# A fixed table for the order of TensorE's work in the steps of a causal attention

**Trace summary.** One profiled execution on the slowest core, in us unless ns is written; L12 is line 12 of the kernel. 1 busy time (PEld: TensorE's weight loads), 2 busy tenths in 40 slices (PEclk: granted clock), 3 DMA queues, 4 the chain that ended last, 5 costly groups with the idle time before them and its releaser, 6 DMA issues.

```text
span 628.7 us, 13345 instructions
## 1 busy us (share of the span) xinstructions
PE 570.0 (91%) x4840; PEld 350.9 (56%) x4840; DVE 442.2 (70%) x1263; ACT 408.6 (65%) x902; POOL 239.8 (38%) x470
## 2 busy tenths in 40 slices
PE   5898999999999898898897899999999999999974
PEld 2453343434343433323645777767778877778753
DVE  5779777777779779846437967648945767566575
ACT  4864766676666666776346787656667767767761
POOL 1354461414041334324012593965333353353422
PEclk8899999999999899988699999999999999999998
DMA  3341422263231320000000000000000000000000
GB/s 103 90 56 28 60 40 40 44 167 50 30 54 26 49 30 3 2 0 3 1 1 2 1 3 1 2 1 2 2 1 2 2 18 2 1 19 2 1 18 17
DMA packets 14565, 15.27 MB, mean 24 GB/s; under 512 B 2878, under 2 KB 10049, under 8 KB 14501
## 3 DMA queue, kind: packets, MB, share of 16 engines
q1 hardware_dynamic: 13951, 14.17, 12.2%
q10 hardware_dynamic: 550, 0.26, 0.1%
HBM read 3.67 MB, written 1.05 MB: 8 GB/s over the span
## 4 chain that ended last, share of the span: by engine, by line
PE 62%; DVE 21%; ACT 9%; issue 4%; POOL 2%; DMA 1%; SPq 0%; POOLq 0%; DVEq 0%; ACTq 0%
PE PS L1658 10%; DVE neg L959 9%; PE PS L1614 8%; PE PS L1768 7%; PE PS L1637 5%; PE PS L1790 5%; PE PS L1837 4%; PE PS L1805 4%; PE PS L1764 4%; PE PS L1846 3%; PE PS L1828 2%; ACT pr L1477 2%; PE PS L1617 2%; DVE sums L1183 1%; ACT probs L1397 1%
## 5 line engine op out<-in xcount | busy, mean ns | idle before, releaser
L1397 ACT ACTIVATE probs<-PS 128x512 f32<-128x512 f32 (+1 forms) x304 | 159.3, 583 | 97.7 <-PE PS L1637 94.6
L959 DVE TENSOR_REDUCE neg<-PS 128x1 f32<-128x640 f32 (+7 forms) x176 | 173.0, 1026 | 46.6 <-PE PS L1617 45.8
L749 POOL TENSOR_SCALAR_AFFINE_SELECT probs<-probs 128x128 f32<-128x128 f32 (+2 forms) x176 | 59.9, 344 | 138.1 <-ACT probs L1397 134.4
L1614 PE MATMUL PS<-kst,qst 72*128 72x512 bf16 (+3 forms) x384 | 98.3, 332 | 10.2 <-DVE neg L959 7.0
L1637 PE MATMUL PS<-qst,kst 75*128 75x512 bf16 (+3 forms) x384 | 100.8, 332 | 6.9 <-ACT probs L1397 4.8
L1477 ACT ACTIVATE pr<-pr,nmin 128x160 f32<-128x160 f32 x256 | 88.1, 419 | 24.8 <-DVE nmin L1171 24.8
L1171 DVE CUSTOM_DVE_ANT_0 pr<-PS,masks 128x160 f32<-128x160 f32 x256 | 65.1, 319 | 25.4 <-PE PS L1790 25.1
L1658 PE MATMUL PS<-probs,va 128*9 128x512 f32 (+3 forms) x768 | 77.0, 521 | 0.0
L1183 DVE TENSOR_REDUCE sums<-pr 128x6 f32<-128x960 f32 (+1 forms) x48 | 49.9, 1040 | 37.2 <-ACT pr L1477 36.4
L1637 PEld LDWEIGHTS PS<-qst,kst 75*128 75x128 bf16 x384 | 32.8, 99 | 48.7 <-ACT probs L1397 23.7
L1614 PEld LDWEIGHTS PS<-kst,qst 72*128 72x128 bf16 x384 | 31.8, 98 | 49.1 <-DVE neg L959 27.8
(11 more groups left out here) (212 smaller groups left out, 867.5 us busy)
## 6 DMA issues: line engine op xcount, KB each, us to landing
qst<-parts SPq DMA_DIRECT2D x63, 64.0 KB
kst<-parts SPq DMA_DIRECT2D x63, 64.0 KB
out_dram<-xs SPq DMA_DIRECT2D x3, 256.0 KB, 2.2
qst<-partsr SPq DMA_DIRECT2D x6, 96.0 KB
kst<-partsr SPq DMA_DIRECT2D x6, 96.0 KB
xs<-in_L_attn_a_x_dram SPq DMA_DIRECT2D x2, 256.0 KB, 4.1
xs<-in_L_attn_a_x_dram SPq DMA_DIRECT2D x1, 512.0 KB, 6.3
wk<-in_L_attn_b_w_k_dram SPq DMA_DIRECT2D x1, 512.0 KB, 5.8
```

Source lines behind the costliest of these rows:

```text
L959: dve.tensor_reduce(neg[:, q % 2, h0:h0 + nh, t], src, X, ALU.max, negate=True).then_inc(max_drained, 1)
L1397: act.activation(probs[:, at % PROB_SLOTS, 0:nh * wide], PS[:, SCORE_BANK[q, u], 0:nh * wide], ACT.Exp).then_inc(exped, 1)
L1614: mm = pe.matmul(PS[:, bank, at:at + ws], qst[i][0:ROWS, h, P * t:P * (t + 1)], kst[i][0:ROWS, h, s0:s0 + ws], start=True, stop=not last_p ...
```

**Starting point.**

| | before |
|---|---|
| median of 3 runs | 635.59 us |
| profiled execution, its own time | 630.62 us |
| profiled execution, span of the trace | 628.7 us |
| TensorE busy | 570.0 us (91%) |
| VectorE busy | 442.2 us (70%) |
| ScalarE busy | 408.6 us (65%) |
| GpSimd busy | 239.8 us (38%) |
| mean granted TensorE clock | 0.966 |
| start of the gather of step 0, of step 2, of step 7 | 92.2, 153.01, 339.3 us |

**Reference program.**

```python
x = x + attn_a(layernorm(x), W, b)
x = x + ffn(layernorm(x), weight_q, weight_scale, bias)
x = x + attn_b(layernorm(x), norm_w, w_q, w_k, w_v, w_out, scorer_w, scorer_b)
x = x + ffn(layernorm(x), weight_q, weight_scale, bias)

def attn_a(x, W, b):                       # the part that the change acts on
    q, k, v = split(einsum('btc,oc->bto', x, W) + b)     # 16 heads, D = 8
    att = einsum('bhtd,bhsd->bhts', q, k) / sqrt(D)
    att = where(causal, att, -inf)
    return einsum('bhts,bhsd->bhtd', softmax(att), v)

def ffn(x, weight_q, weight_scale, bias):
    x_scale = maximum(amax(abs(x)), EPS) / 127.0
    x_q = clip(round(x / x_scale), -128, 127)
    return (x_q @ weight_q.T) * x_scale * weight_scale + bias
```

**Patch.** The times of score, weigh and max items within a step are now three tables of numbers (in parts of a nominal step of 30 us), in place of the sums over columns; `probability_times` and its lags are gone. Five maxima units instead of three are placed a step earlier (`MAX_AHEAD`), weigh groups no longer share one time in pairs, and the gather has a time of its own. The wait ahead of the first early item that uses the maxima's banks is now for the last two users of these banks in the new list instead of for one named gather. The items themselves, their tiles and their semaphores stay; the lists of VectorE, ScalarE and GpSimd follow the same times.

```diff
-SCORE_LAG, WEIGH_LAG, TURN_LAG = 0.04, 0.10, 0.08
-MAX_AHEAD = 3
@@
-def probability_times():
-
-    cols = [PROB_GROUPS[g][3] * n for g, _, n in PROB_UNITS]
-    total, at, scores, done = sum(cols), 0, [], []
-    for c in cols:
-        scores.append(at / total + SCORE_LAG)
-        at += c
-        done.append(at / total)
-    weighs = [done[UNITS_OF[g | 1][-1]] + SCORE_LAG + WEIGH_LAG for g in range(NG)]
-    widths = [P * (t + 1) * n for t, _, n in MAX_UNITS]
-    maxima = []
-    for k in range(NM + 1):
-        x = (sum(widths[:k]) - sum(widths[:MAX_AHEAD])) / sum(widths) + (1 if k < MAX_AHEAD else 0)
-        maxima.append(x * (1 - TURN_LAG) + (TURN_LAG if k == NM or k < MAX_AHEAD else 0))
-    return scores, weighs, maxima
-
-
-SCORE_AT, WEIGH_AT, MAX_AT = probability_times()
+SCORE_AT = [
+    0.000, 0.029, 0.038, 0.111, 0.120, 0.137, 0.155, 0.174, 0.196, 0.204, 0.249, 0.270, 0.278, 0.299, 0.356, 0.364,
+    0.387, 0.396, 0.469, 0.479, 0.502, 0.525, 0.585, 0.610, 0.619, 0.679, 0.688, 0.713, 0.722, 0.795, 0.805, 0.833,
+    0.840, 0.888, 0.928, 0.953, 0.962, 0.991,]
+WEIGH_AT = [
+    0.308, 0.419, 0.445, 0.461, 0.534, 0.628, 0.730, 0.764, 0.895, 1.057, 1.083, 1.143,]
+MAX_AT = [
+    0.816, 0.847, 0.871, 0.937, 0.971, 0.009, 0.047, 0.099, 0.126, 0.163, 0.183, 0.257, 0.287, 0.342, 0.373, 0.405,
+    0.488, 0.511, 0.568, 0.594, 0.661, 0.697, 0.814,]
+MAX_AHEAD, GATHER_AT = 5, 1.215
@@
 def gather_time(q):
-    return copy_time(q, 1) + 1.5
+    return start_a(q) + STEP_A * GATHER_AT
@@
-FIRST_EARLY = min((n, bank, key) for key, (bank, n) in SPOT.items() if bank < 4 and n >= PROJECT_USES[bank])[2]
+FIRST_EARLY = next(x for x in PE_ORDER if x[0] in "fb" and x in SPOT and SPOT[x][0] < 4)
+_first = PE_ORDER.index(FIRST_EARLY)
+LAST_TURNS = [r for r in RING_KEYS if PE_ORDER.index(("f", r[1], r[2]) if r[0] == "f" else ("a", r[0], r[1])) < _first][-2:]
@@
                 if (what, name, at) == FIRST_EARLY:
-                    pe.wait_ge(max_drained, COUNT["gather", (STEPS_A - 2, 0)] + 1)
+                    for turn in LAST_TURNS:
+                        if turn[0] == "f":
+                            taken(pe, turn)
+                        else:
+                            pe.wait_ge(max_drained, COUNT[turn] + 1)
```

**Forecast.** TensorE was taken to set the pace in the causal steps, it and VectorE starving each other in turns; 1.5 us saved in each of seven steps, 10.5 us, gave 635.6 to about 625 us, between 612 and 638 in 8 of 10 cases.

**Effect.** The edit saved 2.6% of the run time.

The changed kernel takes 616.08 us (median, 614.38 to 617.78) against 633.9 us (632.19 to 636.45) of the kernel before: a ratio of 0.974, 95% interval 0.9703 to 0.9776. The profiled execution has a span of 612.4 us instead of 628.7.

The account below looks back on a forecast made before the run.

Parts of the forecast that it names:

- the sum, 10.5 us: Whole saving forecast: 1.5 us a step over seven causal steps whose maxima and scores overlap, from 635.6 to about 625 us.
- The step of the prediction that failed: Causal steps: weigh groups standing one by one save 1.5 us a step, about a third of 5.1 us, over seven steps.
- VectorE's share of the chain of waits: One causal step: reductions to row maxima hold 17.1% of 30 us, some 5.1 us, part of which can be saved.
- The last causal steps may give less: Last causal steps, where other layers' items are mixed in: may gain less than the others; no size given.
- The windowed attention keeps its time: Windowed attention, put at over half of the time: keeps its order and its time.
- The slower rival: Causal steps: bunched units or late maxima lose 1.5 us a step over seven steps, 646 us; slower by over 1%: 0.14.

**Why the time was in the range, and half of the reasons wrong.**

The forecast was 625 us (612 to 638), faster by over 1%; measured were 616.08 us. The direction and the range held, and the sum, 10.5 us, came out as 16 to 18.

- **Main cause.** Of the 16.3 us that the profiled span lost, 15.5 lie in the last two causal steps (38.76 and 46.02 us became 30.44 and 38.88), and most of that is TensorE's clock. Before, TensorE's granted clock stood at 0.50, the lower of its two levels (1.2 instead of 2.4 GHz), for 10.3 us of the first of these steps and 13.6 us of the second; after, it stood at 1.00 throughout both. Half of that time is 12.0 us, an estimate of what it cost. Two of the three low stretches came behind waits of 1.89 us, one for a DMA and one for VectorE's picked indices. Dummy products put into these two waits, with the order left as it was, took 10.2 us of low clock out of the last step and made it 5.1 us shorter, just half of that; the two steps together got 7.7 us shorter and the kernel 5.4 us faster (626.16 us, ratio 0.9923, 0.9897 to 0.995). With the low clock taken off, the last step takes 38.9 to 39.2 us before, after, with the waits filled and with single weigh groups alone: its order is worth nothing. The other 3.5 us or so of the 15.5 are the order's, nearly all in the step from gather 5 to 6. The new order shortens the two waits to nothing and 0.46 us, and the clock stays at 1.00 until past 320 us. The Trainium skill ("TensorE: Matmul & The Clock Gate", "What's actually happening") says that a clock gate follows how busy TensorE has been of late. The traces agree for the second wait: TensorE was busy 1.22 of 3 us around it, and the clock then was 0.50.
- **The step of the prediction that failed: 1.5 us a step over seven steps, from breaking up the pairs of weigh groups that let VectorE run dry for 1.5 us.** Its size was near for plain steps: 30.40 us became 28.98, 28.72 and 28.70. Its cause wasn't. Single weigh groups in the old order took VectorE's 1.5 us waits away and left the step at 30.29 us, with 18.5 us of waits in 100 us instead of 19.0. They even halved VectorE's share of the chain of waits (16.9% to 8.8%), so that share, from which the 1.5 us were estimated, was no measure of what could be saved. Pairs in the new order made a step of 29.43 us. So single groups give 0.1 us alone and 0.7 us in the new table, and the other 1.0 us comes from the new places of scores, maxima and gather together: the maxima's new places alone made steps of 31.9 us and more and a kernel 2.6% slower (648.75 us).
- **"The last causal steps may give less".** They gave nearly all: the table in steps 4 to 7 alone took 618.25 us, in steps 0 to 3 alone 627.4 us, where the kernel before took 632.41. The prediction had not used the page's row on the clock, where the low stretch stood in plain sight (slices 18 to 20 of 40, one of them 0.6).
- **The windowed attention keeps its time.** Right: 290.05 us from the last gather to the end, then 290.46. That is 46% of the span before, not over half.
- **The slower rival, bunched units and late maxima costing 1.5 us a step.** It didn't come in this kernel, but its price was real: with only the maxima by the new table TensorE waited 1.4 us a step in front of the product that turns them, and a plain step took 31.9 us instead of 30.4.
- **A loss that wasn't foreseen.** The first gather starts at 98.98 instead of 92.21 us, as TensorE is at half clock from 57.2 to 60.6 us and from 64.0 to 74.3 us (at 1.00 before); half of these 13.7 us is 6.8 us, the whole loss. The first fall isn't the table's: both kernels do the same work in the same order ahead of it, with waits of 0.6 and 0.25 us, and a kernel with the old order in that step had the same fall, without a second one. The second fall comes behind two waits of 0.56 and 0.38 us for VectorE's reductions. All three profiled kernels with the new places of scores and maxima in step 0 have these two waits, and the clock fell behind them, at 63.7 to 64.7 us; none of the five others has the waits or a fall there (with the maxima alone moved the clock fell later, at 83.6 us). That the waits are the cause wasn't tried by filling them.
- **What is order and what is clock.** With half of the time at half clock taken off, the order gave 4.8 us in the three plain steps, about 1.6 in the two behind them and about 3.5 in the last two: some 10 us, where 10.5 was forecast. The clock gave about 1.7 us in the step from gather 3 to 4 and 12.0 in the last two, and took 6.8 back ahead of the first gather: 6.9 us, for which the forecast had no term at all. That the order's sum came near the forecast is partly luck, as its cause was another and its steps weren't equal. This split is worked out from single traces.

**What to carry to other kernels.**

Read the row of TensorE's clock along with its busy share: a stretch at 99% busy and 0.55 clock hides half an engine, and in the case tried here the cause was the short wait ahead of it. Before a step's gain is put down to its order, take off half of its time at half clock. Where an order is changed, look at the waits that it leaves ahead of dense work, those of half a microsecond too; if one can't be moved, dummy products in it are cheap (eight in each of two waits, in time that was idle anyway, won 5.4 us of this kernel). And take an interleaving whole: parts of a table that wins 2.6% gave between 2.3% faster and 2.6% slower.

**What the runs showed of the hardware.**

- A single wait of 1.89 us, TensorE being busy 1.22 of 3 us around it, was followed by 13.6 us at half clock although it was then busy for 13.49 of them. The Trainium skill ("TensorE: Matmul & The Clock Gate", "HAM oscillation — how this bites in real kernels") tells of a kernel in which each wait of some 3 to 5 us for a DMA made the products behind it start at half clock. These traces agree on what a wait can do, but here waits of 1.89 us came ahead of such falls.
- Short waits don't fix by themselves whether the clock falls. Two waits of about 0.6 and 0.25 us between 55 and 60 us stand in all eight profiled kernels; the clock fell right behind them in two and not in the six others. A wait of 0.68 us ended at 264.53 us, ahead of a fall at 265.4 us, while one of 0.85 us at the same place with single weigh groups was followed by none.
- With 10.2 us less at half clock the last causal step was 5.1 us shorter: in this dense stretch half of the time at half clock was lost.
- The mean clock of a kernel goes mostly with its order: 0.966 in 18 of 28 executions of the kernel before (0.958 to 0.974 in all), 0.981 to 0.984 with single weigh groups, 0.951 to 0.959 with the maxima moved alone. But it isn't fixed by it: ten executions with the pairs joined had 0.949 to 0.973, and ten with the two waits filled 0.966 to 0.979. So the trace of one execution gives the clock of that execution, and a kernel's other executions show how far it holds.
